# A unit of nine wide products between the scores of one pair of tiles and the attends of another

## What was changed

`score` and `attend` now take one chunk `c` at a time, and their caller loops over the chunks, in the same order as before; waits stay at the first chunk and the signal at the last. In the groups 0 to 5 the first unit of the group's fill is issued between the scores and the attends; groups 6 and 7 keep the old order.

```diff
-            def score(t):
+            def score(t, c):
                 b, first, n = TILE[t]
-                pe.wait_ge(kept, kept_count(("q", b, KC - 1)))
-                wait(pe, masked, t // 2 * 2)
-                for c in range(KC):
...
+                if c == 0:
+                    pe.wait_ge(kept, kept_count(("q", b, KC - 1)))
+                    wait(pe, masked, t // 2 * 2)
...
-            def attend(t):
+            def attend(t, c):
                 n = TILE[t][2]
-                pe.wait_ge(p_ready, t + 1)
-                pe.wait_ge(v_biased, (t + 1) % TILES + 1)
-                wait(pe, o_split, (t - 1) // 2 * 2 + 1)
-                for c in range(KC):
...
+                if c == 0:
+                    pe.wait_ge(p_ready, t + 1)
+                    pe.wait_ge(v_biased, (t + 1) % TILES + 1)
+                    wait(pe, o_split, (t - 1) // 2 * 2 + 1)
...
             for g in range(GROUPS):
                 for t in SCORES[g]:
-                    score(t)
+                    for c in range(KC):
+                        score(t, c)
+
+                apart = int(g < GROUPS - 2)
+                for unit in FILLS[g][:apart]:
+                    product(unit)
                 for t in ATTENDS[g]:
-                    attend(t)
-                for unit in FILLS[g]:
+                    for c in range(KC):
+                        attend(t, c)
+                for unit in FILLS[g][apart:]:
                     product(unit)
```

More of the change, by code:

```diff
@@ L397, in attend @@
-            def attend(t):
-                n = TILE[t][2]
-                pe.wait_ge(p_ready, t + 1)
-                pe.wait_ge(v_biased, (t + 1) % TILES + 1)
-                wait(pe, o_split, (t - 1) // 2 * 2 + 1)
-                for c in range(KC):
[L405 to L414, removed]
+                if c == 0:
+                    pe.wait_ge(kept, kept_count(("q", b, KC - 1)))
+                    wait(pe, masked, t // 2 * 2)
@@ new lines, in score @@
+                for q in range(n // T):
+                    for r in range(PAIR):
+                        at = slice(HALF * r, HALF * r + HALF)
+                        to = t % 2 * KC * HALF + c * HALF
+                        mm = pe.matmul(s_bank[T * q:T * q + T, r, to:to + HALF],
+                                       qT[b % 2][at, c, first + T * q:first + T * q + T],
+                                       k_pair[b % 2][at, c, first // T + q, :, :].rearrange("p s k -> p (s k)"),
+                                       start=True, stop=True, tile_position=(HALF * r, T * q))
@@ new lines, in score @@
+                if c == KC - 1:
+                    mm.then_inc(scored, 1)
+            def attend(t, c):
+                n = TILE[t][2]
+                if c == 0:
+                    pe.wait_ge(p_ready, t + 1)
+                    pe.wait_ge(v_biased, (t + 1) % TILES + 1)
+                    wait(pe, o_split, (t - 1) // 2 * 2 + 1)
+                for h in range(HC):
+                    head = c * HC + h
+                    for r in range(max(1, n // HALF)):
+                        at, wide = slice(HALF * r, HALF * r + min(n, HALF)), min(n, HALF)
+                        to = t % 2 * KC * HALF + c * HALF
+                        mm = pe.matmul(o_bank[HD * h:HD * h + HD, r, to:to + wide],
+                                       v_of(t)[at, head * HD:(head + 1) * HD],
+                                       pT_pair[t % 2][at, head, :, :].rearrange("p s t -> p (s t)")[:, 0:wide],
+                                       start=True, stop=True, tile_position=(HALF * r, HD * h))
+                if c == KC - 1:
+                    mm.then_inc(attended, 1)
```

## What the kernel has to compute

```python
def reference(x, w_qkv, w_proj, b_proj):          # x: (4, 32, 98, 384) = B, T, N, C
    return x + attention(group_norm(x))

# group_norm: 32 groups of 12 channels, mean and variance over a batch element
# attention: at each of the 98 positions, over the T = 32 steps, 12 heads of 32
    q, k, v = split_heads(xn @ w_qkv.T)
    attn = einsum('bhnqd,bhnkd->bhnqk', q, k) * hd ** -0.5
    attn = softmax(where(causal_mask, -inf, attn))
    out  = einsum('bhnqk,bhnkd->bhnqd', attn, v)
    return out @ w_proj.T + b_proj
```

## Where the time went without the edit

| | before |
|---|---|
| median of 3 runs (lowest to highest) | 123.48 us (123.22 to 123.98) |
| the profiled execution: its time | 123.33 us |
| its span on the slowest core | 121.6 us |
| TensorE (PE) busy | 105.7 us, 87% |
| VectorE (DVE) busy | 74.5 us, 61% |
| ScalarE (ACT) busy | 58.6 us, 48% |
| GpSimd (POOL) busy | 62.0 us, 51% |
| chain that ended last, on PE | 85% of the span |
| mean granted TensorE clock, by core | 0.997 to 1.000 |

### Its profile

One profiled execution on the slowest core, in us unless ns is written; L12 is line 12 of the kernel. 1 busy time (PEld: TensorE's weight loads), 2 busy tenths in 40 slices (PEclk: granted clock), 3 DMA queues, 4 the chain that ended last, 5 costly groups with the idle time before them and its releaser, 6 DMA issues.

```text
span 121.6 us, 3944 instructions; the slowest of 8 cores (120.5 to 121.6 us)
## 1 busy us (share of the span) xinstructions
PE 105.7 (87%) x1673; PEld 95.6 (79%) x1673; DVE 74.5 (61%) x162; ACT 58.6 (48%) x110; POOL 62.0 (51%) x68
## 2 busy tenths in 40 slices
PE   0010699999999999999999999999999999999990
PEld 0010358799989999888898889999999999887890
DVE  1066769488107920399165937982995699787542
ACT  4045699399553963347773533761741340320200
POOL 7859881500004970089349952990794289162000
PEclk9999999999999999999999999999999999999998
DMA  3999999950000000000000000000000000500464
GB/s 59 223 286 308 303 314 337 320 216 5 0 3 16 5 0 0 5 0 0 5 5 0 8 0 5 0 5 0 5 0 5 5 0 0 193 9 5 194 251 154
DMA packets 3521, 9.88 MB, mean 81 GB/s; under 512 B 528, under 2 KB 1456, under 8 KB 3504
## 3 DMA queue, kind: packets, MB, share of 16 engines
q1 hardware_dynamic: 3504, 9.64, 24.6%
HBM read 7.18 MB, written 2.41 MB: 79 GB/s over the span
## 4 chain that ended last, share of the span: by engine, by line
PE 85%; DMA 8%; DVE 2%; SPq 1%; POOL 0%; issue 0%; ACT 0%; DVEq 0%; ACTq 0%
PE acc L377 32%; PE acc L372 18%; PE acc L374 16%; DMA x_all<-in_x 8%; PE s_bank L391 6%; PE o_bank L410 6%; PE acc L419 5%; PE o_bank L338 2%; DVE raw L622 2%; SPq L306 1%; POOL rstd L772 0%; ACT w_hi L529 0%; DVE x_all L595 0%; DVE var L682 0%; DVEq L140 0%
## 5 line engine op out<-in xcount | busy, mean ns | idle before, releaser
L723 POOL TENSOR_TENSOR probs<-probs,peak 128x384 f32<-128x384 f32 (+1 forms) x13 | 10.8, 834 | 34.9 <-DVE peak L562 34.9
L730 POOL TENSOR_TENSOR p_pair<-probs,inv_pair 128x768 f32<-128x768 f32 (+1 forms) x13 | 19.3, 1483 | 2.2 <-DVE inv_pair L571 0.9
L560 DVE TENSOR_TENSOR probs<-s_bank,mask 128x384 f32<-128x384 f32 (+1 forms) x13 | 7.2, 552 | 21.0 <-PE s_bank L391 21.0
L377 PE MATMUL acc<-x_hi,w_hi 128*128 128x386 f32 (+3 forms) x72 | 17.1, 344 | 0.3 <-ACT w_hi L529 0.3
L377 PE MATMUL acc<-x_lo,w_hi 128*128 128x386 f32 (+3 forms) x72 | 16.9, 342 | 0.0
L377 PE MATMUL acc<-x_hi,w_lo 128*128 128x386 f32 (+3 forms) x72 | 16.9, 342 | 0.0
L485 ACT ACTIVATE k_pair<-acc,k_bias,parity 128x384 f32<-128x384 f32 (+2 forms) x24 | 14.7, 673 | 3.0 <-PE acc L377 2.7
L377 PEld LDWEIGHTS acc<-x_hi,w_hi 128*128 128x128 f32 x72 | 12.6, 189 | 1.2 <-issue 0.5
L377 PEld LDWEIGHTS acc<-x_lo,w_hi 128*128 128x128 f32 x72 | 12.7, 189 | 0.8
L377 PEld LDWEIGHTS acc<-x_hi,w_lo 128*128 128x128 f32 x72 | 12.6, 188 | 0.8
L736 POOL TENSOR_TENSOR x_all<-x_all,v_bias 128x384 f32<-128x384 f32 (+1 forms) x13 | 13.2, 1014 | 0.0
(11 more groups left out here) (80 smaller groups left out, 195.8 us busy)
## 6 DMA issues: line engine op xcount, KB each, us to landing
w_raw<-in_w SPq DMA_DIRECT2D x4, 576.0 KB, 14.6
x_all<-in_x SPq DMA_DIRECT2D x2, 576.0 KB, 6.6
out<-x_all SPq DMA_DIRECT2D x2, 576.0 KB, 3.8
x_all<-in_x SPq DMA_DIRECT2D x2, 512.0 KB, 11.5
x_all<-in_x SPq DMA_DIRECT2D x1, 768.0 KB, 9.6
x_all<-in_x SPq DMA_DIRECT2D x3, 256.0 KB, 12.4
out<-x_all SPq DMA_DIRECT2D x1, 768.0 KB, 3.5
x_all<-in_x SPq DMA_DIRECT2D x1, 432.0 KB, 10.5
```

The source lines that it names most:

```text
L377: mm = pe.matmul(dst, ws[wi][:, KINDS.index(kind), k, e * P:(e + 1) * P], xs[xi][:, k, last - n:last], **flags)
L723: pool.tensor_tensor(p, p, peak[0:n, t % 2, :].unsqueeze(2).to_broadcast([n, H, T]), ALU.subtract).then_inc(shifted, 1)
L730: pool.tensor_tensor(p_pair[t % 2][0:n], probs[t % 2][0:n].unsqueeze(2).to_broadcast([n, H, PAIR, T]), inv_pair[0:n, t % 2].unsqueeze(3).t ...
```

## Measured

New time over old: 1.0117, so slower.

| | before | after |
|---|---|---|
| median (runs) | 123.40 us (4) | 124.94 us (4) |
| lowest to highest | 123.22 to 123.98 | 124.84 to 125.17 |
| profiled execution: time, span | 123.33, 121.6 us | 124.84, 123.1 us |
| TensorE busy | 105.7 us, 87% | 107.0 us, 87% |
| granted TensorE clock, by core | 0.997 to 1.000 | 0.997 to 1.000 |

The ratio is 1.0117, with a 95% interval of 1.0099 to 1.0135: 1.2 to 1.7 us slower.

What follows compares the result with a forecast made beforehand. TensorE was taken to set the time. Two more turns between small and wide products cost 0.08 + 0.10 + 0.09 = 0.27 us a group, about 1.4 us over five groups, giving 124.9 us, range 123.8 to 125.7.

Steps and rivals of the forecast that it cites:

- The bound: On TensorE where the change acts: it goes without a gap and sets the time, the chain on it for 85%.
- The sum: On TensorE in groups 1 to 5: 0.08 + 0.10 + 0.09 = 0.27 us a group, about 1.4 us in all.
- a turn between small and wide: On TensorE in groups 1 to 5: two more switches between small and wide products, adding 0.27 us a group.
- The step that failed: On VectorE: splits of the attends' output, some 1.7 us later, fall into its 1.38 us of waiting; nothing added.
- The prediction's other ground: At the next pair's attends: they come a whole group later, so nothing was added for the later splits.
- The way to the other side: At the attends in some groups: the wide unit covers hidden waits, about 122.8 us; chance 0.05 of over 1% faster.

## Looking back

### Why the prediction was right, and where its reasoning was not

The kernel was predicted at 124.9 us and took 124.94. The main cause of the slowdown: each of the five groups pays two more borders between small products on 64 by 32 tiles of the array and wide products on the whole of it, 0.26 to 0.33 us a group, 1.51 us in all. With the small products alternated among themselves, and no wide product between, the kernel took the time of before (ratio 0.9984). With the attends of four groups parted by a second wide unit those groups took another 0.33 us each.

- The bound. The prediction held that TensorE runs without a gap and sets the time, so that what it loses there is paid in full. It did: the five groups took 1.51 us more, and that is what the kernel lost (a ratio of 1.0117, 1.2 to 1.7 us).
- The sum. It put 0.08 us on the scores ahead of the unit, 0.10 us on the unit's first triple and 0.09 us on its last: 0.27 us a group, 1.4 us in all, 124.9 us. Measured in group 2: 0.12, 0.11 and 0.09 us. The first was mis-sized by 0.04 us, as group 0, from which it was taken, gives its scores 1.13 us where the later groups give 1.17. That the total still came within 0.1 us is luck in part: the five groups lost 1.51 us instead of 1.4, but the sum stood on a median of 123.48 us for the kernel before, which a fourth run brought to 123.40.
- The cause of the border. The prediction called it a turn between small and wide, from the rows. That is true of these products, but size is not what counts: long products of 384 columns on 64 by 32 tiles, put between two wide units, lost 0.33 us, while products of only 64 columns on the whole array lost nothing in the same kind of place. Nor is it the waits at the border: with the waits of the unit and of the attends moved ahead of the scores, scores to unit stayed at 1.17 us and the five groups still took 1.42 us more. Nor the number type: whole-array fp32 between whole-array fp32r products lost nothing. The Trainium skill's page "TensorEngine Tiling (Array Packing)", section Key Properties, says "Changing tiling mode (not just tile) drains the TensorE". The traces agree: scores and attends share the 64 by 32 mode and follow each other for free, and every change of mode and back cost 0.31 to 0.34 us in the trials with inserted products. What the array does in that time the traces don't show. The first weight load behind a change starts only with its product, where into an fp32 set between wide units it ran 0.18 us ahead; but out of that set it was only 0.03 us ahead, and nothing was lost, so late loads alone do not explain it.
- The step that failed: that the later splits of the attends' output would fall into VectorE's 1.38 us of waiting, with little left over. That row is of group 2, and there it came out so: the total, measured from the start of the group's scores, came 0.28 us later (6.06 us instead of 5.78). In the groups 3, 4 and 5 the total had no wait before it, and it came 1.7 us later with the change, behind a wait of 1.64 us for the splits. The attends themselves came 1.90 us later behind the scores (2.95 us instead of 1.05), a little more than the 1.7 of the prediction.
- Why the later splits still cost nothing. The prediction's other ground, that the next attends are a whole group away, carried it, but by little where a group is short: the attends of group 6 had a margin of some 2.2 us, of which 0.8 us were left, and at the y product behind them only some 0.12 us lie between the split that it needs and its start, with no wait of VectorE left ahead of that split. With two units between scores and attends TensorE waited 0.52 us for a transpose and 0.60 us ahead of that y product, and the stretch from the scores of group 6 to the attends of group 7 took 1.5 us longer: that kernel took 126.71 us, where the kernel before took 123.84 in the same set of runs.
- The way to the other side, hidden waits at the attends that the unit would cover, hardly came: no group became shorter. At most a sign of it is in group 5, where the attends took 1.24 us in the kernel before and 1.17 in the changed one.

### What to carry to other kernels

On TensorE, count the changes between tiled and whole-array products in program order, and keep all tiled products of a group together: here each pair of changes between 64 by 32 tiles and the whole array costs 0.3 us, and alternating different products on tiles of that one shape costs nothing. Take the slack of the other engines from the group that has the least of it, and up to each consumer, rather than from a typical group: here the change left 0.8 of some 2.2 us at one consumer and next to nothing at another, and one unit more cost 1.5 us.

### What was not expected of the hardware

A product of 64 columns in fp32 on the whole array took 0.22 us (2.68 us for 12), a third of one of 384 columns (1.93 us for 3, 0.64 us each), although it has a sixth of the columns. The weight loads of such a stretch (24 in 2.76 us) follow one another without idle time, so they may be what sets its pace; no run tests that. And in the records the first wide triple behind the long fp32 set starts 0.3 us early, without any gain or loss in the sum: from the start of the set's last line to that of the triple it is 1.64 us, and from there to the next triple 0.69, against 1.94 and 0.40 in steady state. So a border must be judged over both of its sides.
